# Rows of maxima copied on the chip, and another place for one tile behind each projection, in a fused attention and mixture-of-experts kernel

## The edit

The 16 rows of `mrow` used to be stored to DRAM in one transfer and, once it was complete, loaded in two transfers (even and odd heads) into the spare rows of Q1. Now four transfers, one per head, copy four rows of `mrow` each straight to that head's spare row; the semaphore's counts follow (64 in place of 32 for each half group), and the tensor in DRAM and its semaphore are gone. In `paced`, where a "qk", "ln1" or "xT" tile is followed by a "max" tile, that tile is now placed 4 cost units behind it in place of the projection's full cost (14 or 7), and the tiles after it keep their places. VectorE's order of the tiles is unchanged.

```diff
--- before.py
+++ after.py
@@ -78,16 +78,23 @@
     return out, t
 
 
-def paced(items, total=None, upto=1.0):
+LATER, BEHIND = ("qk", "ln1", "xT"), 4
+
+
+def paced(items, total=None):
 
     places, end = place_times()
-    total = total or sum(COST[use[0]] for use in items)
-    out, cost, k = [], 0.0, 0
-    for use in items:
-        while k < len(places) - 1 and places[k][0] < cost / total * end * upto:
+    total = total or cost_of(items)
+    out, cost, k, owed = [], 0.0, 0, 0
+    for use, after in zip(items, items[1:] + [("",)]):
+        while k < len(places) - 1 and places[k][0] < cost / total * end:
             k += 1
         out.append((places[k][1], *use))
-        cost += COST[use[0]]
+        cost += COST[use[0]] + owed
+        owed = 0
+        if use[0] in LATER and after[0] == "max":
+            owed = COST[use[0]] - BEHIND
+            cost -= owed
     return out
 
 
@@ -311,7 +318,6 @@
             return ctx.enter_context(nc.semaphore(name))
 
 
-        m_dram = nc.dram_tensor("m_dram", (NH, G, HALF), F16).ap()
         ext_dram = nc.dram_tensor("ext_dram", (2, H, EXT), F32).ap()
         xg_dram = nc.dram_tensor("xg_dram", (SLOTS, D), F32).ap()
         dst_dram = nc.dram_tensor("dst_dram", (SLOTS, 1), U32).ap()
@@ -489,7 +495,6 @@
         s_hi = sem("qk_hi_ready")
         s_cross = sem("qk_other_half_copied")
         s_mx = sem("max_ready")
-        s_md = sem("maxima_in_dram")
         s_mrow = sem("max_rows_ready")
         s_sc = sem("scores_ready")
         s_exp = sem("probs_ready")
@@ -613,14 +618,14 @@
                 k = 2 * n + a
                 sp.wait_ge(m_free[at.bank(i)], at.count(i))
                 hold(sp, s_spass)
-                sp.dma_start(m_dram[a].rearrange("g (t c) -> (g t) c", t=TH), mrow[:]).then_inc(s_md, 16)
-                sp.wait_ge(s_md, 16 * k + 16)
-                hold(sp, s_spass)
                 for odd in range(2):
                     top = part(odd)[2].start
-                    sp.dma_start(heads(Q1, slice(top, top + 1), hg, odd)[:, :, a * HALF:(a + 1) * HALF],
-                                 m_dram[a:a + 1, odd:G:2, :]).then_inc(s_mrow, 16)
-                sp.wait_ge(s_mrow, 32 * k + 32)
+                    for j in range(PAIRS):
+                        hd = hg * G + 2 * j + odd
+                        first_row = (2 * j + odd) * TH
+                        sp.dma_start(Q1[top:top + 1, hd, a * HALF:(a + 1) * HALF],
+                                     mrow[first_row:first_row + TH, :]).then_inc(s_mrow, 16)
+                sp.wait_ge(s_mrow, 64 * k + 64)
                 hold(sp, s_spass)
 
             for k, src in enumerate((sg, su)):
@@ -1297,7 +1302,7 @@
                     a, r = divmod(u, UNITS // NH)
                     t, pair = divmod(r, PAIRS)
                     if r == 0:
-                        pe.wait_ge(s_mrow, 32 * (NH * n + a) + 32)
+                        pe.wait_ge(s_mrow, 64 * (NH * n + a) + 64)
                         if a == 0:
                             pe.wait_ge(s_cross, 16 * N_CROSS * (n + 1))
                     if u >= 2 or not first:
@@ -1732,7 +1737,7 @@
                 items = [(i, use) for _, i, use in indexed(schedule) if use[0] not in ("aT", "y")]
                 k = 0
                 while k < len(items) - 1:
-                    if items[k][1][0] in ("qk", "ln1", "xT") and items[k + 1][1][0] == "max":
+                    if items[k][1][0] in LATER and items[k + 1][1][0] == "max":
                         items[k], items[k + 1] = items[k + 1], items[k]
                         k += 1
                     k += 1
```

## The computation

```python
x1 = layernorm(x)
q, k = split(x1 @ W_qk, 2)                 # 8 heads of 64
v = x1 @ W_v
dots = einsum('bhid,bhjd->bhij', q, k) * 64 ** -0.5
bias = conv[:, clip(j - i, -10, 10) + 10]
attn = softmax(dots + bias, axis=-1)
out = einsum('bhij,bhjd->bhid', attn, v) @ W_out + b_out
x = x + layernorm(out)
...                                        # then the feed-forward part
```

## Baseline

| | us |
|---|---|
| median of 3 executions (1016.82 to 1020.43) | 1019.54 |
| the profiled execution's own time | 1017.15 |
| its span in the profile | 1015.4 |
| TensorE matmul busy | 858.2 (85%) |
| VectorE busy | 734.0 (72%) |
| ScalarE busy | 551.2 (54%) |
| GpSimd busy | 320.3 (32%) |
| "max" reductions on VectorE, 496 of them, mean 686 ns | 323.3 |
| idle time of VectorE just before them | 149.6 |

### Profiler output for the unedited kernel

How to read it: one execution, slowest core, us unless ns; L and a number is a source line. 1 busy time by engine, 2 the same in 40 slices (tenths; PEclk the granted TensorE clock), 3 DMA queues, 4 the chain that set the end, 5 groups by cost and what they waited for, 6 DMA issues and landing times.

```text
span 1015.4 us, 17696 instructions
## 1 busy us (share of the span) xinstructions
PE 858.2 (85%) x6273; PEld 420.0 (41%) x6273; DVE 734.0 (72%) x1697; ACT 551.2 (54%) x800; POOL 320.3 (32%) x322
## 2 busy tenths in 40 slices
PE   3668889899889987688899978899988978999774
PEld 1123334334434433343343434244355656775443
DVE  8987986676687676468767856886069847886896
ACT  5834446555555553355366445555764646777651
POOL 8300101001321056132023723201741663433674
PEclk9779999999999999799999999999998989999998
DMA  5310530020030021003000300300030015310611
GB/s 169 100 67 1 169 126 1 1 63 2 1 84 1 2 75 32 1 1 79 9 1 19 74 1 1 82 3 4 12 63 1 11 28 151 125 56 27 177 32 42
DMA packets 48810, 48.02 MB, mean 47 GB/s; under 512 B 8809, under 2 KB 36336, under 8 KB 48730
## 3 DMA queue, kind: packets, MB, share of 16 engines
q1 hardware_dynamic: 43354, 42.27, 15.3%
q0 software_dynamic: 5376, 4.70, 1.5%
HBM read 20.66 MB, written 15.87 MB: 36 GB/s over the span
## 4 chain that ended last, share of the span: by engine, by line
PE 55%; DVE 23%; issue 10%; DMA 5%; POOL 3%; ACT 3%; SPq 1%; DVEq 0%; POOLq 0%; ACTq 0%
PE psX L1284 11%; PE psX L1236 10%; PE psS L1310 8%; PE psS L1311 8%; DVE mxh L1628 4%; DVE KL L1619 3%; DVE Q L1619 3%; DVE probs L1779 2%; PE psS L1359 2%; DVE V L1788 2%; PE psS L1313 2%; PE psS L1360 2%; DVE bst L1493 2%; PE psS L1361 2%; DMA m_dram<-mrow 1%
## 5 line engine op out<-in xcount | busy, mean ns | idle before, releaser
L1628 DVE TENSOR_REDUCE mxh<-psX 128x1 f32<-128x512 f32 x496 | 323.3, 686 | 149.6 <-PE psX L1239 68.8
L985 ACT ACTIVATE probs<-psS 128x1024 f32<-128x1024 f32 x256 | 260.8, 1024 | 266.2 <-PE psS L1313 181.2
L1236 PE MATMUL psX<-K,Q 128*128 128x512 f16 x496 | 184.2, 391 | 50.3 <-DVE KL L1619 20.0
L1310 PE MATMUL psS<-Q,K 128*128 128x512 f16 x512 | 195.6, 382 | 20.0 <-DMA Q<-m_dram 15.1
L1311 PE MATMUL psS<-Q,K 128*128 128x512 f16 x512 | 195.4, 382 | 0.0
L1284 PE MATMUL psX<-probs,V 128*32 128x512 f32 x1024 | 137.2, 608 | 0.1
L1236 PEld LDWEIGHTS psX<-K,Q 128*128 128x128 f16 x496 | 46.5, 98 | 168.6 <-issue 72.1
L827 POOL DMA_INDIRECT xg_dram<-xf,slot x64 | 63.7, 996 | 148.2 <-DVE mine L1727 98.9
L735 POOL TENSOR_TENSOR rstd<-vare,mhalf 128x8 f32<-128x8 f32 (+1 forms) x24 | 34.8, 1452 | 210.7 <-DVE vare L1505 193.8
L1313 PEld LDWEIGHTS psS<-devS,both_of 128*128 128x128 f16 x576 | 56.7, 99 | 70.2 <-issue 3.6
L816 POOL MEMSET Q<- 1x2048 f16 x12 | 21.6, 1798 | 200.6 <-PE psX L1207 200.3
(11 more groups left out here) (236 smaller groups left out, 1643.5 us busy)
## 6 DMA issues: line engine op xcount, KB each, us to landing
xs<-in_L_attn_x_dram SPq DMA_DIRECT2D x8, 512.0 KB, 4.6
Q<-Q SPq DMA_DIRECT2D x16, 256.0 KB
K<-K SPq DMA_DIRECT2D x16, 256.0 KB
K<-KL SPq DMA_DIRECT2D x16, 256.0 KB
y_dram<-xf SPq DMA_DIRECT2D x8, 512.0 KB, 6.3
xg_dram<-xf SPq DMA_DIRECT2D x5, 512.0 KB, 5.5
K<-xg_dram SPq DMA_DIRECT2D x8, 320.0 KB, 3.4
Q<-in_L_ffn_rg_dram SPq DMA_DIRECT2D x8, 256.0 KB
```

The lines of the kernel that those rows point to most:

```text
L985: nc.scalar.activation(probs[:, u % 8, :], psS[u % 2][:], ACT.Exp, scale=SCALE).then_inc(s_exp, 1)
L1236: last = mm(dst, Q1[:, hd, qt * P:(qt + 1) * P], K1[:, hd, h * HALF:(h + 1) * HALF], start=True, stop=not pieces)
L1310: mm(o, K1[:, hd, kt], Q1[:, hd, cols], start=True, stop=False)
L1628: v.tensor_reduce(mxh[:, a, g * TH + qt % TH, h:h + 1], src, AX_X, ALU.max).then_inc(free, 1)
```

## Measured

Faster: a run takes 3.4% less time than it did.

| | before | after |
|---|---|---|
| median, us | 1019.71 | 982.84 |
| lowest and highest | 1016.82 to 1020.43 | 981.87 to 989.21 |
| ratio, 95% interval | | 0.9657 (0.9612 to 0.9701) |
| span of the profiled execution, us | 1015.4 | 980.8 |
| busy: TensorE, VectorE, ScalarE | 858.2, 734.0, 551.2 | 855.0, 732.9, 550.8 |

A forecast was written before the change was run, and what follows sets the result against it. The prediction took TensorE to set the attention stage's time, with only its waits to be won: 1019.5 us less 10 for the maxima's trip through DRAM and 11 for the order of tiles gives 998.5 us, range 981 to 1014.

The forecast's parts named there:

- its second term: Order of tiles in the attention stage: the maxima tile closer behind the projection lets VectorE begin both sooner, winning 11 us.
- TensorE sets the time of the attention, and what can be won are its waits: Attention stage: TensorE is nearly full and sets the time; the diff acts on two kinds of its waits.
- The late maxima tile holds the projection's bank: Projections: VectorE takes the following, late-placed maxima tile first, so the bank comes free late; TensorE waited 21.3 and 14.5 us.
- Of 35.8 us of waits for low parts 11 would be won: TensorE's waits for VectorE's low parts: most should go, part returning as waits for ScalarE or other banks; 11 us counted.
- the other banks of the forecast: Banks other than the projection's, for which TensorE was expected to wait as part of the 35.8 us came back.
- The copies would take 10 us, most of them from one stall: Maxima's trip through DRAM: dropping it removes most of TensorE's 13.69 us stall; 10 of 15.7 us counted.
- the clock's share: After the 13.69 us stall, TensorE ran 4.3 us at granted clock 0.50, worth about 2 us more.
- The way to a slower kernel: Copies held just as long, four completions later than two, crowded tiles delaying a bank ahead of the scores: 1026 us.

## Review

### Why the forecast of the direction was right and the size of its second term was not

The main cause of the 35 us is the place of the maxima tile that VectorE takes ahead of a projection. It now stands closer behind the projection, and TensorE's waits for the low parts of projections (what VectorE computes once ScalarE has written the high part, and what frees the projection's bank) fell from 35.8 us to 13.5. With the new place alone the kernel took 997.75 us, 24 us less than before (ratio 0.9765); with the four copies of the maxima on the chip alone, in place of the trip through DRAM, it took 1010.6 us, 10 us less (0.990). The prediction was 998.5 us, in a range of 981 to 1014; 982.84 was measured, near the lower end.

**TensorE sets the time of the attention, and what can be won are its waits: held.** Its waits in that stage fell from 79.8 us to 47.2, by 32.6, and the span by 34.6; the busy times hardly moved (858.2 to 855.0 us). With VectorE taking the tiles in the order of the list (the swap of the two tiles left out) and nothing else changed, the waits fell by 35.5 us and the span by 40.3; matmul busy time in the stage was 5.5 us less there.

**The late maxima tile holds the projection's bank: held, and shown.** VectorE took the maxima tile first, idled for it (1.62 us at the projection that was followed), and freed the projection's bank, one of three, late, so TensorE waited about 1 us at each of 37 places. Leaving out VectorE's swap, and nothing else, gave 980.06 us (ratio 0.9604), 40 us less than before, and with the swap gone the new places gave nothing measurable more (975.57 us, ratio 0.9592 to its own kernel before, intervals overlapping). So the late place cost nothing measurable by itself, while the swap cost 40 us with the tile placed late and still some 18 us with it placed nearer (0.9765 against 0.9592): the 24 us are the pair's. The change repairs the pair from the side of the place; repairing it from the side of the swap is worth 40 us against 24. With the copies on the chip as well it was not run; TensorE still waited 22.4 us for rows of maxima in the kernel without the swap. The swap was there so that VectorE would not wait for ScalarE's high part; the traces put that wait at 36.9 us in total (20.7 + 16.2) without the swap, and it cost less than the swap did.

**Of 35.8 us of waits for low parts 11 would be won, the rest coming back as waits for ScalarE or for other banks: this term was too small.** 24 us were won with the new places alone. The waits for low parts fell from 35.8 us to 13.8, by 22, and TensorE's waits for other maxima tiles, the other banks of the forecast, fell too (13.2 to 8.8 us). What came back was elsewhere and about 7 us: the waits for rows of maxima went from 15.1 to 18.0 us, and idle time with no releaser shown from 2.8 to 6.9. ScalarE, which I had expected to bind next, still waits 223.8 us for TensorE's scores in the changed kernel (163.3 + 60.5). Of what is left, 5.1 us are three waits of 1.7 us ahead of the attention's output product, as long as before the change. Some projections also still show the full wait (1.06 us); there TensorE's block of value products lies between the projection and the maxima tile, which is likely the reason but was not tested.

**The copies would take 10 us, most of them from one stall: the size held, which is in part luck, as the picture did not.** 10 us were measured for the copies alone. But the stall was 10.41 us there and 7.65 in the full change, from 13.69, so it gave 3.3 us and not most of the 10. TensorE's waits in the stage fell by 5.7 us and the span by 7.6 in that one trace, and where the rest of the 10 us lies is not shown; the new copies were held for up to 11.4 us, where an undisturbed set waits 1.1 us at most. Nor did the clock's share come back: the granted clock is 0.50 for about 4.5 us after the stall, as before. What holds them are GpSimd's indirect writes of four bytes each to the table of the tokens' destinations (`dst_dram`). Without those writes TensorE did not wait for the copies at all, and then the trip through DRAM and the copies on the chip were equal: the last row of maxima came at 656.55 and 656.23 us. So the gain of the copies appears to be one held link in place of two, not a shorter path. The Trainium skill, "DMA: Bandwidth & Descriptors", Specifications, says that below 512 B the engines do a read-modify-write. The writes here are of that kind, but the runs show only that they hold the other transfers, not by what.

**The way to a slower kernel (copies held just as long, tiles that crowd and make TensorE wait for a bank): did not come.** TensorE's waits for other maxima tiles became less (13.2 to 7.5 us in the full change), and of the stall 6 us went.

### What to carry to other kernels

When one engine takes tiles out of order, ask when the tile taken first will be there, not only what the other one would have waited for: a swap that hides one engine's latency can hold a bank of a small ring (three here), and the engine that feeds the ring pays. Undo each half of such a pair by itself before tuning either. A transfer that looks slow at two places and not at fourteen others has a neighbour: look at which transfers are under way there before shortening it.

### What the runs showed of the hardware that was not expected

Sixteen back-to-back indirect transfers for each batch row, of four bytes per token to DRAM, moved almost no bytes (1 GB/s from 376 to 383 us), yet they stretched the completion of unrelated small transfers from about 1 us to 11.4 us, and stopped VectorE at two places (3.87 and 5.3 us), and ScalarE (5.8 us) and TensorE (4.51 us) at one, in the changed kernel. All of it went when those writes were left out (one execution). The rows at the second place:

```profile
555.11 1.02 ACT L990 ACTIVATE probs<-psS 128x1024 f32<-128x1024 f32 x1 [5.81 <-issue]
556.62 0.69 DVE L1633 TENSOR_REDUCE mxh<-psX 128x1 f32<-128x512 f32 x1 [5.33 <-issue]
557.37 0.61 PE L1241 MATMUL psX<-K,Q 128*128 128x512 f16 x1 [4.51 <-issue]
```

That engines stop which wait for none of the writes could mean that their instructions came late, but this stays open: from 542 to 562 us no packet of an instruction queue begins in the profile.

The jump back of the loop is another place. The Trainium skill, "Runtime: NRT & Kernel Launch", Instruction fetch mechanics, says that a taken branch out of the loaded window makes the engine fetch by DMA before it goes on. The trace agrees in so far as TensorE stood still at the jump back, after 160 of the 256 units, for 2.80 us before, 2.46 in the changed kernel and 2.66 without the writes; no row shows the fetch itself. The long standstills lie elsewhere, with 128 and 191 units done, in the middle of the loop's body, so this branch does not explain them.
